# Moving small per-pair arithmetic to GpSimd and small evacuations to ScalarE, with a new walk of the first stages

**Profile.** The page is one execution under the profiler, slowest core; times in us unless marked ns, Lnnn a source line. Parts: engine busy times, 40 slices in busy tenths (PEclk is TensorE's granted clock), DMA queues, the critical chain, the costliest instruction groups (busy, mean ns, idle before and its releaser), DMA issues.

```text
span 111.1 us, 1854 instructions; the slowest of 8 cores (110.1 to 111.1 us)
## 1 busy us (share of the span) xinstructions
PE 103.0 (93%) x638; PEld 88.4 (80%) x638; DVE 93.0 (84%) x271; ACT 75.9 (68%) x169; POOL 11.9 (11%) x24
## 2 busy tenths in 40 slices
PE   4998999999999999999999999999999999977940
PEld 3437597879888888799999998989999999856740
DVE  0569998959977997999996988879799999989790
ACT  3116398988998489396936958686674677899800
POOL 3414620000000000000000000000000052600300
PEclk9999999999999999999999999999999999999997
DMA  3499900000000000000000000000000000000083
GB/s 84 121 303 323 326 32 6 0 0 0 0 3 0 0 0 6 0 0 0 0 0 0 0 6 0 3 0 0 6 0 0 0 0 0 0 0 0 8 258 118
DMA packets 2602, 4.45 MB, mean 40 GB/s; under 512 B 289, under 2 KB 1698, under 8 KB 2594
## 3 DMA queue, kind: packets, MB, share of 16 engines
q1 hardware_dynamic: 2448, 4.28, 12.1%
q10 hardware_dynamic: 146, 0.07, 0.2%
HBM read 3.30 MB, written 1.05 MB: 39 GB/s over the span
## 4 chain that ended last, share of the span: by engine, by line
PE 70%; DVE 11%; ACT 8%; DMA 5%; issue 1%; POOL 1%; SPq 1%; DVEq 0%
PE ps_a L502 6%; PE ps_a L513 5%; PE ps_a L503 5%; DMA x_b<-in_data 5%; PE ps_b L502 5%; PE ps_b L513 5%; PE ps_b L503 5%; PE ps_b L437 4%; PE ps_a L437 3%; PE ps_b L527 3%; PE ps_a L527 3%; PE ps_a L528 3%; PE ps_a L535 3%; PE ps_b L535 3%; PE ps_b L528 3%; ACT xc_a L675 2%
## 5 line engine op out<-in xcount | busy, mean ns | idle before, releaser
L634 ACT ACTIVATE gates_a<-ps_a,bias 128x256 f32<-128x256 f32 (+2 forms) x39 | 19.4, 560 | 5.8 <-PE ps_a L535 5.3
L634 ACT ACTIVATE gates_b<-ps_b,bias 128x256 f32<-128x256 f32 (+2 forms) x39 | 19.3, 564 | 3.3 <-PE ps_b L535 3.2
L502 PE MATMUL ps_b<-h_hi_b,W_hi 128*128 128x256 f32 (+2 forms) x39 | 13.3, 354 | 0.0
L502 PE MATMUL ps_a<-h_hi_a,W_hi 128*128 128x256 f32 (+2 forms) x39 | 12.5, 335 | 0.0
L503 PE MATMUL ps_b<-h_hi_b,W_lo 128*128 128x256 f32 (+2 forms) x39 | 12.3, 328 | 0.0
L503 PE MATMUL ps_a<-h_hi_a,W_lo 128*128 128x256 f32 (+2 forms) x39 | 12.3, 328 | 0.0
L960 POOL TENSOR_TENSOR rstd_b<-var_b,neg_half 128x4 f32<-128x4 f32 x2 | 2.2, 1102 | 74.3 <-DVE var_b L760 74.3
L513 PE MATMUL ps_b<-h_lo_b,W_hi 128*128 128x256 f32 (+2 forms) x39 | 9.1, 330 | 0.0
L513 PE MATMUL ps_a<-h_lo_a,W_hi 128*128 128x256 f32 (+2 forms) x39 | 9.1, 328 | 0.0
L640 ACT ACTIVATE gates_a<-cell_a 128x512 f32<-128x512 f32 (+2 forms) x11 | 5.7, 515 | 3.9 <-DVE cell_a L827 2.4
L502 PEld LDWEIGHTS ps_b<-h_hi_b,W_hi 128*128 128x128 f32 x39 | 7.4, 189 | 1.0 <-issue 0.5
(11 more groups left out here) (176 smaller groups left out, 258.7 us busy)
## 6 DMA issues: line engine op xcount, KB each, us to landing
x_a<-in_data SPq DMA_DIRECT2D x2, 256.0 KB, 5.8
xc_a<-in_data SPq DMA_DIRECT2D x1, 512.0 KB, 7.7
hT_a<-in_data SPq DMA_DIRECT2D x1, 512.0 KB, 8.4
xo_a<-in_data SPq DMA_DIRECT2D x1, 512.0 KB, 9.3
out_x<-xo_b SPq DMA_DIRECT2D x2, 192.0 KB, 2.7
out_x<-xo_a SPq DMA_DIRECT2D x2, 192.0 KB, 2.2
x_b<-in_data SPq DMA_DIRECT2D x2, 128.0 KB, 2.4
x_b<-in_data SPq DMA_DIRECT2D x1, 256.0 KB, 5.6
```

The source lines that it names most:

```text
L502: mm(ps, W_hi[:, p - 1, 0, c], x_hi, start=True, stop=False)
L634: nc.scalar.activation(S.gate[scratch(k)][:, gate, 0:w], S.ps[b.bank][:, 0:w], ACT.Tanh, bias=bias[:, c:c + 1], scale=gate_scale(p, gate)) ...
```

**Old kernel.**

| what | before |
|---|---|
| time, median of 3 runs | 113.19 us |
| time of the profiled execution | 113.32 us |
| its span, on the slowest core | 111.1 us |
| TensorE (PE) busy | 103.0 us (93%) |
| VectorE (DVE) busy | 93.0 us (84%) |
| ScalarE (ACT) busy | 75.9 us (68%) |
| GpSimd (POOL) busy | 11.9 us (11%), 24 instructions |
| chain that ended last, by engine | PE 70%, DVE 11%, ACT 8%, DMA 5% |

**Task.**

```python
h = relu(layernorm(x))                      # x: 128 batches x 128 tokens x 128 channels
h = relu(einsum('ts,bsh->bth', adj, h @ Wg0 + bg0))
h = relu(einsum('ts,bsh->bth', adj, h @ Wg1 + bg1))
for p in 1, 2, 3, 4:                        # an LSTM over every window of p tokens
    last = lstm_last(Wih[p-1], Whh[p-1], bih[p-1], bhh[p-1], windows(h, p))
    h[:, last token of each window] = last
x = x + h
h = relu(layernorm(x))
Wh = h @ W                                  # graph attention
e = leaky_relu(Wh @ a1 + (Wh @ a2).T), masked where adj == 0
x = x + softmax(e) @ Wh
```

**Change tried.** On GpSimd now: the epsilon added to the variance and the negated mean (new item ep), the shift (sh, as a product of the negated mean and the reciprocal deviation), and the sum and halving of the LSTM bias (bias.3). On ScalarE now: the evacuations that make `neg_B`, `M_bias` and the first columns of `W_ext` (bias.0, 1, 2), and the normalizing of stream B's pairs 1 and 3, which VectorE did in two steps (ce, sc). `minus_one` becomes a 128x128 tile, so that the first product gives the negative directly. The order of all four engines is new: stream B's first half goes ahead (U.0, H.0, M.0, R.0 each before its second half has reached the same stage), and near the end transposes and products stand in another order.

```diff
-    "tensor": """BU.0 Bbias.1 BU.1 BH.0 BH.1 Bbias.2 BM.0 BM.1 AU.0 BR.0 BR.1 AH.0 Bg.0 Bo.0 AM.0 AU.1 Bg.1
-        AH.1 Bo.1 AR.0 AM.1 Ag.0 Ao.0 AR.1 Bg.2 Bo.2 Ag.1 Ao.1 Bx.3 Bg.3 Bq.3 Ag.2 Ao.2 Bo.3 Ax.3 Ag.3 Aq.3
-        Bg.4 Bo.4 Ao.3 Bx.5 Bg.5 Bq.5 Bo.5 Ag.4 Ao.4 Bx.6 Ax.5 Ag.5 Aq.5 Bg.6 Bq.6 Bo.6 Ao.5 Ax.6 Ag.6 Aq.6
-        Bg.7 Bo.7 Ao.6 Bx.8 Bg.8 Bq.8 Bo.8 Ag.7 Ao.7 Bx.9 Bg.9 Bq.9 Bo.9 Ax.8 Ag.8 Aq.8 Ao.8 Bx.10 Bg.10
-        Bq.10 Bo.10 Ax.9 Ag.9 Aq.9 Ao.9 BT.0 BT.1 Bv.0 Ax.10 BV.0 Ag.10 Bv.1 Aq.10 Ao.10 BV.1 Av.0 BW.0 Av.1
-        BW.1 AT.0 AT.1 AV.0 AV.1 BS.0 BW.2 AW.0 BS.1 AW.1 AW.2 AS.0 BPT.0 AS.1 BPT.1 Bout.0 Bout.1 Bout.2
+    "tensor": """BU.0 Bbias.1 BH.0 Bbias.2 BU.1 BM.0 BH.1 BR.0 BM.1 AU.0 AU.1 AH.0 BR.1 AH.1 Bg.0 AM.0 Bo.0
+        Bg.1 Bo.1 AR.0 AM.1 Ag.0 Ao.0 AR.1 Bg.2 Bo.2 Ag.1 Ao.1 Bx.3 Bg.3 Bq.3 Ag.2 Bo.3 Ao.2 Ax.3 Ag.3 Aq.3
+        Bg.4 Bo.4 Ao.3 Bx.5 Bg.5 Bq.5 Bo.5 Ag.4 Ao.4 Bx.6 Ax.5 Ag.5 Aq.5 Bg.6 Bq.6 Ao.5 Bo.6 Ax.6 Ag.6 Aq.6
+        Bg.7 Ao.6 Bo.7 Bx.8 Bg.8 Bq.8 Bo.8 Ag.7 Ao.7 Bx.9 Bg.9 Bq.9 Ax.8 Bo.9 Ag.8 Aq.8 Ao.8 Bx.10 Bg.10
+        Bq.10 Bo.10 Ax.9 Ag.9 Aq.9 BT.0 BT.1 Ao.9 Ax.10 Bv.0 Ag.10 Aq.10 BV.0 Ao.10 Bv.1 BV.1 Av.0 BW.0 AT.0
+        AT.1 BW.1 BW.2 AV.0 Av.1 AV.1 BS.0 AW.0 BS.1 AW.1 AW.2 AS.0 AS.1 BPT.0 BPT.1 Bout.0 Bout.1 Bout.2
         APT.0 APT.1 Aout.0 Aout.1 Aout.2""",
-    "scalar": """Bnm.0 Bnm.2 BU.0 BU.1 Anm.0 Anm.1 Bsplit.1 Bsplit.2 AU.0 BR.0 BR.1 Bsplit.3 Anm.2 Anm.3 Bg.0
-        AU.1 Bo.0 Bt.0 Bg.1 Bo.1 AR.0 Bt.1 Bsplit.4 Ag.0 Ao.0 At.0 AR.1 Bg.2 Bo.2 Ag.1 Bt.2 At.1 Ao.1 Bg.3
-        Bq.3 Ag.2 Ao.2 At.2 Bo.3 Bt.3 Ag.3 Aq.3 Bg.4 Bo.4 Bt.4 At.3 Ao.3 Bg.5 Bq.5 Bo.5 Ag.4 Ao.4 At.4 Bt.5
-        Ag.5 Aq.5 Bg.6 Bq.6 At.5 Ao.5 Bo.6 Bt.6 Ag.6 Aq.6 Bg.7 Bo.7 Bt.7 At.6 Ao.6 Bg.8 Bq.8 Bo.8 Bt.8 Ag.7
-        Ao.7 At.7 Bg.9 Bq.9 Bo.9 Bt.9 Ag.8 Aq.8 Ao.8 At.8 Bg.10 Bq.10 Bo.10 Bt.10 Ag.9 Aq.9 Ao.9 At.9 BV.0
-        Ag.10 Aq.10 Ao.10 BV.1 At.10 BW.0 BW.1 AV.0 AV.1 BW.2 Bleaky.0 Bleaky.1 Bexp.0 Aleaky.0 Bexp.1
-        Aleaky.1 Aexp.0 Bout.0 Aexp.1 APT.0 APT.1""",
-    "vector": """Bst.0 Bag.0 Bst.1 Bva.0 Bag.1 Bva.1 Bbias.0 Bce.1 Bst.2 Bsh.0 Bag.2 Bsh.1 Bva.2 Bst.3 Bsc.1
-        Bag.3 Bsh.2 Bva.3 Bce.3 Ast.0 Bsc.3 Ast.1 Aag.0 Aag.1 Ava.0 Ast.2 Aag.2 Ast.3 Ava.1 Ava.2 BH.0 Aag.3
-        Ash.0 Ash.1 BH.1 Bbias.3 Bbias.1 Ava.3 Bbias.2 BM.0 Ash.2 BM.1 Bsplit.1 Bsplit.2 Ash.3 Br.0 AH.0
-        Br.1 Ay.0 Bsplit.3 AM.0 Bi.0 Bw.0 AH.1 Bh.0 Bi.1 Bl.0 Ar.0 Bw.1 AM.1 Bh.1 Bl.1 Ai.0 Aw.0 Ar.1 By.0
-        Bi.2 Ah.0 Ai.1 Bw.2 Bh.2 Bl.2 Aw.1 Ah.1 Al.0 Al.1 Bf.3 Bi.3 Bc.3 Ai.2 Aw.2 Ah.2 Al.2 Bbias.4 Bw.3
-        Bh.3 Bl.3 Af.3 Ai.3 Bi.4 Ac.3 Bw.4 Bh.4 Bl.4 Aw.3 Bsh.3 Ah.3 Al.3 Bsplit.4 Bf.5 Ai.4 Bi.5 Bc.5 Aw.4
-        Ah.4 Al.4 Bw.5 Bh.5 Bl.5 Af.5 Ai.5 Ac.5 Bf.6 Bi.6 Bc.6 Aw.5 Ah.5 Al.5 Bw.6 Bh.6 Bl.6 Af.6 Ai.6 Bi.7
-        Ac.6 Bw.7 Bh.7 Bl.7 Aw.6 Ah.6 Al.6 Bf.8 Bi.8 Bc.8 Bw.8 Bh.8 Bl.8 Ai.7 Aw.7 Ah.7 Al.7 Bf.9 Bi.9 Bc.9
-        By.1 Bw.9 Bh.9 Bl.9 Ai.8 Af.8 Ac.8 Aw.8 Ah.8 Bf.10 Al.8 Bi.10 Bc.10 Ay.1 Bw.10 Bh.10 Af.9 Bl.10 Ai.9
-        Ac.9 BT.0 Aw.9 Bm.0 Ah.9 Al.9 BT.1 Bm.1 Bm.2 Bm.4 Bm.3 Ai.10 Af.10 Ac.10 Bm.5 Aw.10 Ah.10 Al.10 AT.0
-        AT.1 Am.0 Am.1 Am.4 Am.2 Am.3 Am.5 AW.0 Btop.0 AW.1 AW.2 Btop.1 Bsub.1 Atop.0 BPT.0 BPT.1 Atop.1
-        Bout.0 Asub.1 Bout.1 Bout.2 Aout.0 Aout.1 Aout.2""",
-    "pool": """Bpw.0 Bpw.1 Bpw.2 Bpw.3 Apw.0 Apw.1 Apw.2 Apw.3 Bm.6 Bm.7 Am.6 Am.7 Bout.0""",
+    "scalar": """Bbias.0 Bnm.0 Bnm.1 BU.0 Bnm.2 Bnm.3 Bsplit.1 BU.1 Bbias.1 Bbias.2 Anm.0 Anm.1 Anm.2 BR.0
+        Anm.3 AU.0 Bsplit.2 AU.1 BR.1 Bsplit.3 Bg.0 Bo.0 Bt.0 Bg.1 Bo.1 AR.0 Bt.1 Ag.0 Ao.0 AR.1 At.0 Bg.2
+        Bo.2 Bt.2 Ag.1 Ao.1 Bsplit.4 At.1 Bg.3 Bq.3 Ag.2 Ao.2 At.2 Bt.3 Bo.3 Ag.3 Aq.3 Bg.4 Bo.4 Bt.4 Ao.3
+        At.3 Bg.5 Bq.5 Bo.5 Ag.4 Bt.5 At.4 Ao.4 Ag.5 Aq.5 Bg.6 Bq.6 Ao.5 At.5 Bt.6 Bo.6 Ag.6 Aq.6 Bg.7 Bo.7
+        Bt.7 Ao.6 At.6 Bg.8 Bq.8 Bo.8 Bt.8 Ag.7 Ao.7 At.7 Bg.9 Bq.9 Bo.9 Bt.9 Ag.8 Aq.8 Ao.8 At.8 Bg.10
+        Bq.10 Bo.10 Bt.10 Ag.9 Aq.9 Ao.9 At.9 Ag.10 Aq.10 Ao.10 BV.0 At.10 BV.1 BW.0 BW.1 BW.2 AV.0 AV.1
+        Bleaky.0 Bleaky.1 Bexp.0 Aleaky.0 Bexp.1 Aleaky.1 Aexp.0 Bout.0 Aexp.1 APT.0 APT.1""",
+    "vector": """Bst.0 Bag.0 Bst.1 Bag.1 Bst.2 Bag.2 Bst.3 Bag.3 Ast.0 Aag.0 Ast.1 Ast.2 Ast.3 Aag.1 BH.0
+        Aag.2 Aag.3 BM.0 BH.1 Bbias.4 BM.1 Br.0 Bsplit.1 Bsplit.2 AH.0 Br.1 AM.0 Bi.0 By.0 AH.1 Bw.0 Bh.0
+        Bi.1 Ar.0 Bw.1 AM.1 Bh.1 Bl.0 Bl.1 Ai.0 Ar.1 Bsplit.3 Bi.2 Aw.0 Bw.2 Ah.0 Ai.1 Bh.2 Bl.2 Aw.1 Ah.1
+        Al.0 Al.1 Bf.3 Bi.3 Bc.3 Ai.2 Aw.2 Ah.2 Al.2 Bw.3 Bh.3 Bl.3 Ay.0 Af.3 Ai.3 Bi.4 Ac.3 Bw.4 Bh.4 Bl.4
+        Aw.3 Ah.3 Al.3 Bf.5 Bi.5 Bc.5 Ai.4 Ay.1 Bw.5 Bh.5 Aw.4 Ah.4 Al.4 Bl.5 Bsplit.4 Af.5 Ai.5 Bf.6 Ac.5
+        Bi.6 Bc.6 Aw.5 Ah.5 Al.5 Bw.6 Bh.6 Bl.6 Af.6 Ai.6 Bi.7 Ac.6 Bw.7 Bh.7 Bl.7 Aw.6 Ah.6 Al.6 Bf.8 Bi.8
+        Bc.8 Bw.8 Bh.8 Bl.8 Ai.7 Aw.7 Ah.7 Al.7 Bi.9 Bf.9 Bc.9 By.1 Bw.9 Bh.9 Bl.9 Ai.8 Af.8 Ac.8 Aw.8 Bf.10
+        Ah.8 Bi.10 Bc.10 Al.8 Bw.10 Bh.10 Bl.10 Af.9 Ai.9 Ac.9 BT.0 Aw.9 Ah.9 Al.9 Bm.0 BT.1 Bm.1 Bm.2 Ai.10
+        Af.10 Ac.10 Bm.4 Aw.10 Bm.3 Ah.10 Bm.5 Al.10 AT.0 Am.0 Am.1 AT.1 Am.4 Am.2 Am.3 Am.5 AW.0 Btop.0
+        AW.1 AW.2 Btop.1 Bsub.1 BPT.0 Atop.0 BPT.1 Atop.1 Bout.0 Asub.1 Bout.1 Bout.2 Aout.0 Aout.1 Aout.2""",
+    "pool": """Bep.0 Bpw.0 Bep.1 Bsh.0 Bpw.1 Bsh.1 Bep.2 Bpw.2 Bsh.2 Bep.3 Bpw.3 Bsh.3 Aep.0 Apw.0 Aep.1
+        Aep.2 Apw.1 Ash.0 Bbias.3 Aep.3 Ash.1 Apw.2 Ash.2 Apw.3 Ash.3 Bm.6 Bm.7 Am.6 Am.7 Bout.0""",
...
-        minus_one = sb("minus_one", [1, P])
+        minus_one = sb("minus_one", [P, P])
         bias = sb("bias", [P, NBIAS])
         ones = sb("ones", [P, P])
         ident = sb("ident", [P, P])
...
                 N.rstd_ready = sem(f"rstd{n}_ready_" + c)
                 S.norm.append(N)
             S.shift = sb("shift_" + c, [P, GB])
+            S.minus_mean = sb("minus_mean_" + c, [P, GB])
+            S.mean_negated = sem("mean_negated_" + c)
             S.shift_ready = sem("shift_ready_" + c)
             S.x_in = [sem(f"x{j}_in_" + c) for j in range(len(X_PIECES["AB"[s]]))]
             S.pair_scaled = [sem(f"pair{j}_scaled_" + c) for j in range(GB // 2)]
...
                 pe.wait_ge(bg1_in, 16)
                 pe.wait_ge(dense_in, 16)
                 mm(A.ps[1][:, 0:P], neg_B[:, :], Wg1_sb, start=True, stop=False)
-                mm(A.ps[1][:, 0:P], minus_one[:, :], bg1_row[:, :], start=False, stop=True).then_inc(prep_mm, 1)
+                mm(A.ps[1][:, 0:P], minus_one[0:1, :], bg1_row[:, :], start=False, stop=True).then_inc(prep_mm, 1)
             elif kind == "bias" and k == 2:
                 pe.wait_ge(late_in, 16)
                 mm(A.ps[NBANK - 1][:, 0:2], WT_sb, a_sb, start=True, stop=True).then_inc(W_scores_mm, 1)
...
 
             if kind == "nm":
                 N = S.norm[0]
-                act.wait_ge(S.shift_ready, k + 1)
+                act.wait_ge(S.shift_ready, len([j for j in by_scalar_norms(S) if j <= k]))
                 for b in (2 * k, 2 * k + 1):
                     c = slice(b * P, (b + 1) * P)
                     last = nc.scalar.activation(S.hn[:, c], N.x[:, c], ACT.Relu, bias=S.shift[:, b:b + 1],
...
                     last = nc.scalar.activation(S.prob[:, c], S.prob[:, c], ACT.Exp, bias=S.minus_most[:, n:n + 1],
                                                 scale=1.0)
                 last.then_inc(S.prob_ready[k], 1)
+            elif kind == "bias" and k == 0:
+                act.wait_ge(prep_mm, 1)
+                act.wait_ge(adjT_in, 16)
+                nc.scalar.activation(neg_B[:, :], A.ps[0][:, 0:P], ACT.Copy, scale=b0_column)\
+                    .then_inc(neg_B_ready, 1)
+            elif kind == "bias" and k == 1:
+                act.wait_ge(prep_mm, 2)
+                nc.scalar.activation(M_bias[:, :], A.ps[1][:, 0:P], ACT.Copy, scale=-1.0)\
+                    .then_inc(M_bias_ready, 1)
+            elif kind == "bias" and k == 2:
+                act.wait_ge(W_scores_mm, 1)
+                act.wait_ge(late_in, 16)
+                nc.scalar.activation(W_ext[:, 0:2], A.ps[NBANK - 1][:, 0:2], ACT.Copy)
+                nc.scalar.activation(W_ext[:, WH], W_sb, ACT.Copy).then_inc(W_ext_ready, 1)
             elif kind == "split":
                 from_dram, hi, _ = split_of(k)
                 act.wait_ge(weights_in[k - 1], 16)
...
                 for b in (2 * k, 2 * k + 1):
                     last = nc.vector.bn_aggr(N.mv[:, b, :], N.stats[:, b, :])
                 last.then_inc(N.moments_ready, 1)
-            elif kind == "va":
-                dve.wait_ge(N.moments_ready, k + 1)
-                nc.vector.tensor_scalar(N.var[:, pair(k)], N.mv[:, pair(k), 1], EPS, None, ALU.add)\
-                    .then_inc(N.var_ready, 1)
-            elif kind == "sh":
-                dve.wait_ge(N.rstd_ready, k + 1)
-                nc.vector.scalar_tensor_tensor(S.shift[:, pair(k)], N.mv[:, pair(k), 0], -1.0, N.rstd[:, pair(k)],
```

(51 more changed lines are left out.)

**Effect.** Run time went up by 1.6%.

The change makes the kernel slower. It takes 114.85 us (median of 4 runs, 114.79 to 115.09) against 113.21 us before (median of 4); the ratio is 1.0163, with a 95% interval of 1.014 to 1.0186 (the two medians alone divide to 1.0145). The forecast was 112.8 us, in a range of 112.0 to 113.7 us.

A forecast was written before the change was run, and what follows sets the result against it. TensorE was taken to bound the kernel from about 20 to 88 us, leaving gains only before and after: 113.19 - 0.1 (head) - 0.3 (tail) = 112.8 us, with a range of 112.0 to 113.7 us.

The forecast's parts named there:

- The sooner start: At the kernel's start: ScalarE has B's first two pairs by about 7.7 us, so the first real product gains 0.5 us.
- the head nets 0.1 us: Before the LSTM: at most 1.2 us gained, against about 1.1 us of new waits for ScalarE, leaving 0.1 us gained.
- a gain of up to 1.2 us: Before the LSTM: the most the head can give, 0.5 us from starting sooner and 0.7 us from closing gaps.
- Another 0.7 us are gaps: From 8.86 us to the first LSTM product at 19.07 us: 10.21 us hold 9.5 us of work, the rest gaps.
- The term for new waits of TensorE on ScalarE (1.1 us): In the head: new waits for ScalarE at B's second U, its H, and A's second U, about 1.1 us.
- The strongest way to the other side: Loaded ScalarE delays A's second U and B's R evacuations over 1.5 us, no tail gain: 113.8 us; chance of slower 0.25.
- The tail gives 0.3 us: In the tail: A's transposes come about 1 us sooner, but only VectorE's idle 0.4 us is winnable; 0.3 us taken.

**Why the prediction was wrong.**

**The main cause.** GpSimd, which before computed one power per pair of batches (0.70 us) and waited for VectorE between most of them, had to do four instructions per pair, one after the other. At 1.63 us a pair it became the engine that the head, the stretch before the first LSTM product, waits for. Its list ran without a wait from 7.60 to 17.97 us, and stream A, which stands at its end, got its normalized input too late. With stream A's epsilon and shift back on VectorE and the bias sum last on GpSimd, and all the rest of the change in place, the kernel took 113.40 us, a ratio of 0.9997 to before (0.9972 to 1.0022), where the change gave 1.0163. With only the move to GpSimd made in the old kernel it took 115.86 us, 2.6 us more than before.

**The sooner start: right.** The forecast was that, with the shift on GpSimd and no longer queued behind statistics of a later load, ScalarE has B's first two pairs by about 7.7 us and TensorE starts 0.5 us sooner. On the core shown ScalarE ended the second pair at 7.95 us, and TensorE began at 7.10 us instead of 8.86 us; over the eight cores it began 0.76 us sooner on average. The mechanism was right for the first two pairs, for which GpSimd had nothing else to do. It was carried over to the six that follow without asking what they cost there.

**The step that failed: "the head nets 0.1 us".** The sum had two terms, a gain of up to 1.2 us and new waits for ScalarE of 1.1 us, and none for GpSimd. The trace of before had the numbers for it: the power took 0.70 us for 128x2 elements on GpSimd, and adding three more instructions to each of eight pairs and four for the bias sum could not be free. Measured, the small ones take 0.20 to 0.24 us each, and a pair has 0.27 us of gaps besides, so that eight pairs need 8 x 1.63 = 13.0 us, against 8 x 0.70 = 5.6 us before. B's last two pairs come only with the load, whose statistics VectorE starts at 6.74 us; these two and A's four are six pairs, 9.8 us, and the bias sum is busy for another 0.84 us. Instead of a gain of 0.1 us the head lost 1.74 us on the cores shown and 2.09 us on the average core. On VectorE the same epsilon took 0.16 us and the shift, negation included, 0.15 us, between instructions that it had to do anyway.

The Trainium skill, in the page "GPSIMD Engine Reference", section "4.1 Engine selection", names VectorE for elementwise work on a tile. The trace agrees for these small tiles: the epsilon takes 0.23 us on GpSimd and 0.16 us on VectorE, and the shift takes two instructions (0.22 and 0.20 us) instead of one of 0.15 us. In the page "Perfetto Trace Analysis", section "GPSIMD Engine Instruction", the Trainium skill advises timing GpSimd by the spacing of its starts and not by the durations shown; here that is the difference between 1.36 us of busy time and 1.63 us of spacing per pair, and the spacing is what the kernel paid.

**"Another 0.7 us are gaps": misread.** This part of the 1.2 us came from counting ten groups of products at 0.89 us between the first product and the LSTM. The trace of before has no such gaps: TensorE is busy for 3.14 of 3.14 us from 8.86 to 12 us and for 8.00 of 8.00 us from there to 20 us. In its chain the ten groups take 9.46 us and not 8.9 us, the first two of them 1.13 and 1.09 us. The idle time came with the change: on the core shown 0.63 us from 8.86 to 12 us, 0.49 us of it at a wait for B's second half, and 1.06 us from 16 to 20 us, at waits for A.

**The term for new waits of TensorE on ScalarE (1.1 us): not the cause.** With B's pairs 1 and 3 (of pairs 0 to 3) given back to VectorE, ScalarE had 1.76 us less to do in the head and the kernel took 115.71 us, more than with the change as it is. And with only A's epsilon and shift on VectorE, ScalarE's added work in place, the time was that of the kernel before. ScalarE did end last at many of TensorE's waits, as the engine that writes the normalized pairs, but it had itself been waiting for GpSimd: for the second pair of A 0.96 us.

**The strongest way to the other side was named with the wrong engine.** It was that ScalarE, with more work, holds up A's second U and the evacuation of B's R, priced at 113.8 us; the measured 114.85 us lies 1 us beyond. What it had right is the direction and the place: TensorE waited 0.30 and 0.54 us at A's second U, and ScalarE evacuated B's first R only from 17.80 us, behind A's third pair.

**"The tail gives 0.3 us": not seen.** From the first LSTM product to the end of the chain both kernels take the same, 89.40 us before and 89.41 us after, once the two groups of A that moved ahead (1.75 us) are counted. VectorE stayed full from 88 to 98 us (9.58 and 9.70 of 10 us). The idle 0.4 us there were not won by the new order.

**What the order of GpSimd's list adds.** The list holds A's first two shifts back behind work that is not urgent. With each shift directly behind its power and the bias sum last, the kernel took 114.39 us, 0.46 us less. The remaining 1.1 us went only when A's epsilon and shift left GpSimd.

**What the rest of the change is worth.** The new walk, the small evacuations and the pairs on ScalarE give nothing by themselves: with A's epsilon and shift on VectorE the ratio to before is 0.9997, and with B's as well 1.0024 (1.0003 to 1.0045). The average core even shows a small loss that the slowest core's time hides: its span is 111.23 us in both of these kernels, against 110.86 and 110.87 us before. No run says which part of the change makes these 0.4 us; in both kernels TensorE idles for 0.14 to 1.20 us between 8.86 and 12 us, where before it idled on no core. These parts do soften the move: with the move alone the loss was 2.6 us and with all of the change 1.6 us. In the old order VectorE waited 1.23 us for the power of B's fourth pair, in front of most of A's statistics; the new order has taken that wait off VectorE. This reading is from the trace, and no run took that wait away by itself.

**What to carry to other kernels.**

An engine with a busy share of 11% may be a full one in the stretch where the work goes: count what it must do there, per unit of work and with the gaps between its instructions, against the time in which its results are needed. Tiny arithmetic moved off a busy engine is paid by its place in a serial chain, not by its size: here the whole change gave VectorE 3.4 us less to do, and the kernel lost 1.6 us. And where a list of work serves two streams, look at the last item of the second stream, not at the first of the first.

**What was not expected of the hardware.**

- Small instructions on GpSimd: 0.23 us for adding a constant to 128x2 elements and 0.20 us for a product of 128x2, but 0.70 us for a power of the same size. They are nearly the same in all traces of this case, but for a few single ones of up to 0.42 us.
- The warm-up did not end at one time. In the kernel before, the last four warm-up records took from 1.88 us (core 4) to 2.94 us (core 3), so that the first real product could start at 7.1 us on one core and only at 8.3 us on another, in one and the same execution. The granted clock was 1.00 for all of it, so it does not show this difference.
- The clock fell on single cores behind waits of TensorE that other cores passed without a fall: 0.57 and 0.60 from 20 to 24 us on two of eight cores, all of which had idled for 1.3 us from 16 to 20 us, and 0.65 from 12 to 16 us on one core behind a wait of 1.2 us. In these executions such a core ended 0.7 to 2.5 us later than the cores without a fall, and the time of the kernel is that of the slowest core. The Trainium skill, in the page "TensorE: Matmul & The Clock Gate", section "What's actually happening", has two levels of the clock, 1.2 and 2.4 GHz, set by how busy TensorE has been; the values between them in the rows are then a mix of both levels within one stretch, as in a row of 0.57.
